# Graph attention and a mixture of experts: rows routed to their two experts instead of all rows through all eight

## The chip, the cores and the metric

One NeuronCore of a Trainium2 chip runs the whole program in one launch. The metric is the device time of one execution in microseconds, as the median of three.

## The reference

A graph of 2,500 nodes (256 features) and 80,000 edges goes through four layers, each added to its input: graph attention with 4 heads, a mixture of 8 experts of which each row uses two, graph attention with 8 heads and a dense part, and a second mixture. The layer that is changed:

```python
x = x + _L0_gnn_ref(_layernorm(x, axis=-1), src, dst, ...)
x = x + _L0_ffn_ref(_layernorm(x, axis=-1)[None], ...)[0]       # the layer that is changed
x = x + _L1_gnn_ref(_layernorm(x, axis=-1), edge_index, ...)
x = x + _L1_ffn_ref(_layernorm(x, axis=-1)[None], ...)[0]

def _moe(tokens, router_w, w1, b1, w2, b2):                     # tokens: 2500 x 256
    probs = jax.nn.softmax(tokens @ router_w.T, axis=-1)        # 8 experts
    rw, re = jax.lax.top_k(probs, 2)
    rw = rw / jnp.maximum(rw.sum(-1, keepdims=True), 1e-12)
    combine = zeros((N, 8)).at[arange(N)[:, None], re].set(rw)
    out = tokens
    for e in range(8):
        h = jax.nn.gelu(tokens @ w1[e] + b1[e], approximate=False)
        out = out + combine[:, e:e + 1] * (h @ w2[e] + b2[e])
    return out
```

## The kernel before

The nodes are padded to 2,560 rows, 20 tiles of 128, or five blocks of 512. After the first message loop one block of code normalizes the rows and transposes them, and a second one computes the router, sends every block of rows through every expert (40 turns), adds each result with its weight, zero for six experts of eight, and makes the next layer's queries, keys and values; the values go to a table in HBM. Products are done as three matmuls on a high and a low part of each operand, which ScalarE and VectorE split. Then the edge phase of the third layer begins: GpSimd gathers the table's rows for 625 tiles of 128 edges, first into a staging area while edge scores and weights are computed, then into the ring that the message loop reads. One step of that loop makes a one-hot of 4 x 128 destinations on VectorE, multiplies four gathered tiles by their weights, and TensorE sums them. The gathers can't begin before the table is written, and the message loop can't begin before the weights are done.

Of the kernel before, what the change touches and what calls it, by code (L numbers as in the profile page):

```python
# [32 lines left out]
U32 = mybir.dt.uint32  # L33
F32R = mybir.dt.float32r
# [5 lines left out]
P = 128  # L40
N = 2500
D = 256
# [48 lines left out]
ROUND = float(3 << 22)  # L91

# [21 lines left out]
@contextmanager  # L114
def steps_of(eng, first, end, step):

    assert first % step == 0 and end % step == 0
    with eng.Fori(first // step, end // step) as turn:
        yield turn * step

# [426 lines left out]


def normalize(nc, s, w, tag, loads=(), finish=None, retired=()):

    BANKS = 6
    PARTS = slice(0, 3 * SUB), slice(3 * SUB, NT)
    with ExitStack() as ctx:
        m = Phase(nc, ctx, tag)
        stats = m.sb("stats", [P, NT, 6])
        mean, gap, var, std, rstd, shift = (m.sb(n, [P, NT]) for n in ("mean", "gap", "var", "std", "rstd", "shift"))
        ps_t = [m.ps(f"ps_t{i}", [P, TB]) for i in range(BANKS)]  # L560
        loaded, chain = m.sem("loaded"), m.sem("chain")
        stats_ready, var_ready, std_ready, shift_ready = (m.sem(n) for n in ("stats_ready", "var_ready", "std_ready", "shift_ready"))
        xn_ready = [m.sem("xn_early"), m.sem("xn_late")]
        turned, copied, lows_ready = m.sem("turned"), m.sem("copied"), m.sem("lows_ready")

        with nc.Block() as block:
            finished = finish(block, m) if finish is not None else None

            @block.sync
            def _(sp):  # L570
                for dst, src in loads:
                    sp.dma_start(dst, src, allow_slow_non_contiguous=True).then_inc(loaded, 16)
                if loads:
                    sp.wait_ge(loaded, 16 * len(loads))

            @block.gpsimd
            def _(pool):
                for sem in retired:
                    pool.sem_clear(sem)

            @block.vector
            def _(dve):
                link = Chain(dve, chain)

                def statistics(tiles):

                    for a in range(tiles.start, tiles.stop):
                        if finished is not None and a == FINISH_GROUP * (a // FINISH_GROUP):
                            dve.wait_ge(finished, a // FINISH_GROUP + 1)
                        dve.bn_stats(stats[:, a, :], s.x[:, a, :]).then_inc(stats_ready, 1)  # L590

                def variance(tiles):

                    dve.wait_ge(stats_ready, tiles.stop)
                    link(dve.tensor_tensor(mean[:, tiles], stats[:, tiles, 1], stats[:, tiles, 4], ALU.add))
                    link(dve.tensor_scalar(mean[:, tiles], mean[:, tiles], 0.5, None, ALU.mult))
                    link(dve.tensor_tensor(gap[:, tiles], stats[:, tiles, 1], stats[:, tiles, 4], ALU.subtract))
                    link(dve.tensor_tensor(gap[:, tiles], gap[:, tiles], gap[:, tiles], ALU.mult))
                    link(dve.tensor_scalar(gap[:, tiles], gap[:, tiles], 0.25, LN_EPS, ALU.mult, ALU.add))
                    link(dve.tensor_tensor(var[:, tiles], stats[:, tiles, 2], stats[:, tiles, 5], ALU.add))  # L600
                    link(dve.scalar_tensor_tensor(out=var[:, tiles], in0=var[:, tiles], scalar=1.0 / D, in1=gap[:, tiles], op0=ALU.mult, op1=ALU.add))
                    dve.sem_inc(var_ready, 1)

                early, late = PARTS
                statistics(early)
                variance(early)
                statistics(slice(late.start, late.start + 2))
                dve.wait_ge(std_ready, 1)
                link(dve.reciprocal(rstd[:, early], std[:, early]))
                link(dve.scalar_tensor_tensor(out=shift[:, early], in0=mean[:, early], scalar=-1.0, in1=rstd[:, early], op0=ALU.mult, op1=ALU.mult))  # L610
                dve.sem_inc(shift_ready, 1)
                statistics(slice(late.start + 2, late.stop))
                variance(late)
                dve.wait_ge(std_ready, 2)
                link(dve.reciprocal(rstd[:, late], std[:, late]))
                for a in range(late.start, late.stop):
                    dve.tensor_scalar(s.xn[:, a, :], s.x[:, a, :], mean[:, a:a + 1], rstd[:, a:a + 1], ALU.subtract, ALU.mult).then_inc(xn_ready[1], 1)
                for i in range(NB * KB):
                    dve.wait_ge(copied, i + 1)
                    cols = slice((i // KB) * TB, (i // KB + 1) * TB)  # L620
                    low_part(dve, w.xt[1][:, i % KB, cols], ps_t[i % BANKS][:, :], w.xt[0][:, i % KB, cols]).then_inc(lows_ready, 1)

            @block.scalar
            def _(act):
                def deviation(part):
                    act.wait_ge(var_ready, part + 1)
                    act.activation(std[:, PARTS[part]], var[:, PARTS[part]], ACT.Sqrt).then_inc(std_ready, 1)

                deviation(0)
                act.wait_ge(shift_ready, 1)  # L630
                for a in range(PARTS[0].stop):
                    act.activation(s.xn[:, a, :], s.x[:, a, :], ACT.Identity, scale=rstd[:, a:a + 1], bias=shift[:, a:a + 1]).then_inc(xn_ready[0], 1)
                    if a == PARTS[0].stop - 3:
                        deviation(1)
                for i in range(NB * KB):
                    act.wait_ge(turned, i + 1)
                    high_part(act, w.xt[0][:, i % KB, (i // KB) * TB:(i // KB + 1) * TB], ps_t[i % BANKS][:, :]).then_inc(copied, 1)

            @block.tensor
            def _(pe):  # L640
                for i in range(NB * KB):
                    b, kb = i // KB, i % KB
                    if (b + 1) * SUB <= PARTS[0].stop:
                        pe.wait_ge(xn_ready[0], (b + 1) * SUB)
                    else:
                        pe.wait_ge(xn_ready[1], (b + 1) * SUB - PARTS[0].stop)
                    if i >= BANKS:
                        pe.wait_ge(lows_ready, i - (BANKS - 1))
# [583 lines left out]
def pass_messages(nc, s, block, between, g, stage, backs, tag, weight, most, acc, H, loads=()):  # L1232
# [12 lines left out]
    with ExitStack() as ctx:  # L1245
# [103 lines left out]
        def _(act):  # L1349
# [14 lines left out]
            if most is not None:  # L1364
                act.wait_ge(most_kept, len(pieces))
# [54 lines left out]
def finish_attention(block, m, s, acc, H):  # L1420
# [8 lines left out]
    def _(dve):  # L1429
# [8 lines left out]
        for i, tiles in enumerate(groups):  # L1438
            share = s.xn[:, tiles, :].rearrange("p a (h o) -> p a h o", h=H)
            dve.tensor_tensor(share, rows[:, tiles, :, 0:O], inv[:, tiles, :].unsqueeze(3).broadcast_to([P, FINISH_GROUP, H, O]), ALU.mult).then_inc(shared, 1)  # L1440
            if i >= 2:
                add_kept(i - 2)
# [1260 lines left out]
```

## Time and profile before

| | before |
|---|---|
| time, median of 3 runs | 2404.45 us (2400.48 to 2404.7) |
| span of the profiled execution | 2391.8 us (its own time is not among the three) |
| TensorE matmul busy | 1734.4 us, 73% |
| VectorE busy | 1746.7 us, 73% |
| GpSimd busy | 1369.3 us, 57% |
| ScalarE busy | 635.2 us, 27% |
| first message loop ends | 900.4 us |
| first expert matmul | 947.2 us |
| first staged gather of the third layer | 1269.2 us |
| last step of its message loop | about 2085 us |

The lower four rows are places in the profiled execution, counted from its start. Shares of busy time are averages over stages that have different limits; what the change is worth is read from the stretch where it acts.

### The profile page before, as it was taken

The page shows a single profiled execution, that of the slowest core. Times are in us where ns is not written, and L with a number is a line of the kernel's source. Part 1 is how long each engine was busy: PE and PEld are TensorE (multiplying, and loading weights), DVE is VectorE, ACT ScalarE, POOL GpSimd, SP SyncE. Part 2 cuts the span into 40 slices and gives each one's busy share as a digit, 9 for nine tenths or more (in the row PEclk, how much of TensorE's full clock was granted, in tenths as well). Part 3 has the DMA queues.
Part 4 walks back from the last instruction along what each step waited for, and adds up shares of the span by engine and source line. Part 5 has one row for each costly group of instructions (what it writes and reads, how often), then busy time and mean ns, then how long its engine had stood idle before and what let it go on. Part 6 is the DMA issues. An engine that isn't in the chain of part 4 may idle for free. (4 is left out here: it accounts for less than half of the span.)

```text
span 2391.8 us, 37962 instructions
## 1 busy us (share of the span) xinstructions
PE 1734.4 (73%) x10655; PEld 1375.4 (58%) x10655; DVE 1746.7 (73%) x2746; ACT 635.2 (27%) x1452; POOL 1369.3 (57%) x1451
## 2 busy tenths in 40 slices
PE   4697036888665664999985999404688999758498
PEld 4476024566444452899974777403466666547387
DVE  6788735899555557555674888996599999786676
ACT  4364100000000004454521333104011111125464
POOL 4777777777777772000026777778777777700060
PEclk9799578999777887899997999856899999879799
DMA  5646645666333332000005666753466666430100
GB/s 157 211 150 215 203 125 159 211 209 194 105 106 106 105 102 71 1 2 19 1 31 188 212 207 209 246 185 117 145 215 217 211 213 200 125 105 1 44 10 35
DMA packets 119979, 321.05 MB, mean 134 GB/s; under 512 B 37105, under 2 KB 62985, under 8 KB 106339
## 3 DMA queue, kind: packets, MB, share of 16 engines
q0 software_dynamic: 62304, 170.45, 24.7%
q1 hardware_dynamic: 54239, 143.57, 17.1%
q10 hardware_dynamic: 3364, 6.16, 0.8%
q8 instruction: 33, 0.54, 0.1%
q14 instruction: 39, 0.32, 0.0%
HBM read 249.14 MB, written 70.96 MB: 134 GB/s over the span
## 5 line engine op out<-in xcount | busy, mean ns | idle before, releaser
L1397 DVE TENSOR_TENSOR ms_msg<-e_ring,ms_ps_w 128x1040 f32<-128x1040 f32 (+1 forms) x352 | 438.4, 1245 | 287.1 <-SPq L1340 284.2
L1414 PE MATMUL ms_ps_m<-ms_msg,ms_pick 128*128 128x260 f32 x1408 | 404.3, 444 | 210.0 <-DVE ms_msg L1397 125.5
L972 POOL DMA_INDIRECT e_ring<-table,e_index x465 | 445.0, 957 | 141.5 <-issue 137.4
L1414 PEld LDWEIGHTS ms_ps_m<-ms_msg,ms_pick 128*128 128x128 f32 x1408 | 301.0, 222 | 313.3 <-issue 260.6
L1414 PE MATMUL ms_ps_m<-ms_msg,all_xn 128*128 128x272 f32 x1408 | 382.0, 419 | 82.3 <-issue 55.7
L972 POOL DMA_INDIRECT e_ring<-table,l_index x369 | 359.4, 974 | 114.2 <-issue 110.7
L1414 PEld LDWEIGHTS ms_ps_m<-ms_msg,all_xn 128*128 128x128 f32 x1408 | 267.1, 199 | 197.1 <-issue 148.0
L847 PE MATMUL sc_ps_e<-sc_keys,sc_hot 125*128 125x100 bf16 (+1 forms) x3840 | 293.7, 230 | 22.3 <-DVE all_xn L792 19.6
L1014 POOL DMA_INDIRECT w_staged<-table,l_stage_index x256 | 262.1, 1024 | 81.6 <-issue 66.3
L847 PEld LDWEIGHTS sc_ps_e<-sc_keys,sc_hot 125*128 125x128 bf16 x3840 | 256.1, 98 | 71.7 <-DVE all_xn L792 25.1
L792 DVE TENSOR_REDUCE all_xn<-sc_ps_e 128x800 f32 (+1 forms) x240 | 235.5, 984 | 15.2 <-PE sc_ps_e L847 11.8
L750 ACT ACTIVATE sc_rows<-sc_ps_b 125x512 bf16<-125x512 f32 x320 | 173.1, 595 | 254.7 <-PE sc_ps_b L835 227.5
L1014 POOL DMA_INDIRECT e_ring<-table,e_stage_index x160 | 163.5, 1022 | 48.5 <-issue 43.2
L673 POOL DMA_INDIRECT line<-all_score,graph_first_edge x20 | 19.5, 976 | 297.9 <-DVE all_score L1901 293.3
L1355 ACT ACTIVATE ms_ps_w<-all_xn 128x16 f32 x176 | 33.0, 187 | 572.1 <-DVE ms_msg L1397 571.2
L1392 DVE TENSOR_TENSOR all_acc<-all_acc,ms_ps_m 128x260 f32 (+1 forms) x352 | 151.4, 430 | 2.1 <-PE ms_ps_m L1414 1.3
L1355 ACT ACTIVATE ms_ps_w<-e_weight 128x32 f32 x176 | 35.4, 201 | 388.8 <-DVE ms_msg L1397 376.6
L835 PE MATMUL sc_ps_b<-sc_pair,sc_which 128*128 (+1 forms) x320 | 100.7, 400 | 46.5 <-DMA sc_pair<-src_pair 39.4
L1383 DVE SCALAR_TENSOR_TENSOR ms_pick<-graph_dst_col,graph_tile_base,ms_ps_lane 128x512 f32<-128x512 f32 x176 | 131.1, 745 | 0.8 <-DVE all_acc L1371 0.8
L1383 DVE SCALAR_TENSOR_TENSOR all_xn<-graph_dst_col,graph_tile_base,ms_ps_lane 128x512 f32<-128x512 f32 x176 | 131.6, 748 | 0.0
L141 DVE TENSOR_TENSOR moe_hidden_low<-all_acc,moe_hidden_high 128x512 fp32r<-128x512 f32 x80 | 55.0, 692 | 88.7 <-ACT moe_hidden_high L136 88.4
L2411 POOL TENSOR_TENSOR all_xn<-all_xn,last_b 128x256 f32<-128x256 f32 x20 | 19.4, 1007 | 175.3 <-DVEq L2353 175.3
(463 smaller groups left out, 3029.2 us busy)
## 6 DMA issues: line engine op xcount, KB each, us to landing
ahead<-w_staged SPq DMA_DIRECT2D x32, 1056.0 KB, 4.5
e_ring<-ahead SPq DMA_DIRECT2D x32, 1056.0 KB, 5.1
ahead<-e_ring SPq DMA_DIRECT2D x20, 1040.0 KB, 4.4
e_ring<-ahead SPq DMA_DIRECT2D x20, 1040.0 KB, 5.1
e_ring<-table,e_index POOLq DMA_INDIRECT x465, 2.8
e_ring<-table,l_index POOLq DMA_INDIRECT x369, 2.8
w_staged<-L_ffn_w SPq DMA_DIRECT2D x2, 2048.0 KB
w_staged<-table,l_stage_index POOLq DMA_INDIRECT x256
```

The lines of the kernel that those rows point to most:

```text
L141: return dve.tensor_tensor(low, value, high.bitcast(F32), ALU.subtract)
L750: act.activation(rows[0:KEYS, q, half * HALF:(half + 1) * HALF], ps_b[(2 * q + half) % 4][0:KEYS, :], ACT.Copy).then_inc(rows_kept, 1)
L792: dve.tensor_reduce(edge[:, bass.ds(it * ITEM + sub * SL, SL), :], found, AX.X, ALU.max).then_inc(picked, 1)
L835: pe.matmul(ps_b[(2 * i + half) % 4][:, :], which[:, :], b[:, i, half * HALF:(half + 1) * HALF], start=True, stop=True).then_inc(spread, 1)
L847: mm = pe.matmul(ps_e[lane][:, t * SLOT:t * SLOT + C], hot[0:KEYS, q % HOTS, cols], keys[0:KEYS, part, :, :].rearrange("p g h -> p (g h)") ...
L972: pool.indirect_dma_start(out=g.ring[:, slot * QUAD + i // GT, i % GT, :], out_offset=None, in_=s.table[:, :], in_offset=bass.IndirectOffs ...
L1014: pool.indirect_dma_start(out=stage.rows[:, b, t, :], out_offset=None, in_=s.table[:, :], in_offset=bass.IndirectOffsetOnAxis(ap=stage.ind ...
L1355: act.activation(ps_w[q % COPIES][:, 0:GT * H].rearrange("p (t h) -> p t h", h=H), weight[:, bass.ds(group * GT, GT), :], ACT.Copy).then_i ...
L1383: dve.scalar_tensor_tensor(out=pick[:, b, :, :], in0=s.dst_col[:, bass.ds(group * GT, GT)].unsqueeze(2).broadcast_to([P, GT, P]), scalar=s ...
L1392: dve.tensor_tensor(into, into, ps_m[(q - LATE) % DEPTH][:, 0:W], ALU.add).then_inc(added, 1)
L1397: dve.tensor_tensor(msg[:, b, :, 0:R].rearrange("p t (h o) -> p t h o", h=H), ring[:, bass.ds(slot, 1), :, :].rearrange("p a t (h o) -> p ...
L1414: mm = pe.matmul(ps_m[b][:, 0:W], pick[:, b, t, :], msg[:, b, t, :], start=t == 0, stop=t == GT - 1)
```

## The change

The two blocks of code between the message loops become one, `routed_experts`. Each block of 512 rows is normalized and transposed, its router logits are computed, each row's two experts are chosen, and the row's place in each expert's region of a buffer in HBM comes from ranks that TensorE counts with a triangular matrix. GpSimd scatters the rows there, 40 indirect transfers. A table of at most 27 tiles of 256 rows, in rounds over the experts, is computed at run time; each tile is loaded, transposed, put through its one expert and stored. GpSimd gathers the two answers of each row back, 40 transfers, and sums three of the five blocks itself, VectorE the other two. The values of the next layer now come before all node scores, and 3 batches of staged gathers stand before the scatters of the scores, which stood ahead of all gathers. The buffer of answers is filled with a constant during the first message loop, by four transfers that ScalarE issues. In the message loop of the third layer two of the four one-hots of a step are made on ScalarE, as relu(1 - |lane - destination|).

```diff
+        offset = m.sb("offset", [P, GT])
+        one = m.sb("one", [P, 1])
+        gap = m.sb("gap", [P, GT - OURS, P]) if OURS < GT else None
...
+                if OURS == GT:
+                    (group,) = step_values(ENG.Activation, n, slice(2, 3), (NG - 1,), (False,))
+                else:
+                    tile, group = step_values(ENG.Activation, n, slice(1, 3), (NT - 1, NG - 1), (False, False))
+                    act.activation(offset[:, OURS:GT], s.dst_col[:, bass.ds(group * GT, GT)][:, OURS:GT], ACT.Identity,
+                                   scale=-1.0, bias=s.tile_base[:, bass.ds(tile, 1)]).then_inc(offset_set, 1)
                 if later(fixed, COPIES):
                     act.wait_ge(msg_ready, n - (COPIES - 1))
                 act.activation(ps_w[q % COPIES][:, 0:GT * H].rearrange("p (t h) -> p t h", h=H), weight[:, bass.ds(group * GT, GT), :],
                                ACT.Copy).then_inc(weight_set, 1)
+                if OURS < GT:
+                    act.wait_ge(offset_set, n + 1)
+                    for t in range(OURS, GT):
+                        wide = act.activation(gap[:, t - OURS, :], s.lane_row[:, :], ACT.Abs, bias=offset[:, t:t + 1])
+                    wide.then_inc(gap_set, 1)
                 if TAILS:
                     if later(fixed, DEPTH):
                         act.wait_ge(summed, n - (DEPTH - 1))
                     act.activation(msg[:, b, :, R:W], most[:, bass.ds(group * GT, GT), :], ACT.Copy).then_inc(tail_ready, 1)
+                if OURS < GT:
+                    act.wait_ge(gap_set, n + 1)
+                    act.activation(pick[:, b, OURS:GT, :], gap[:, :, :], ACT.Relu, scale=-1.0, bias=one[:, 0:1]).then_inc(late_pick_ready, 1)
...
+            if most is None:
+                rows = 8 * SENT_ROWS // ANSWER_FILLS
+                for i in range(ANSWER_FILLS):
+                    into = s.answered[i * rows:(i + 1) * rows, :].rearrange("(p r t) d -> p r (t d)", p=P, t=2)
+                    act.dma_start(into, s.low_fill[:, 0:2 * D].unsqueeze(1).broadcast_to([P, into.shape[1], 2 * D])).then_inc(s.answers_filled, 16)
...
-                    dve.scalar_tensor_tensor(out=pick[:, b, :, :], in0=s.dst_col[:, bass.ds(group * GT, GT)].unsqueeze(2).broadcast_to([P, GT, P]),
-                                             scalar=s.tile_base[:, bass.ds(tile, 1)], in1=lane_row.unsqueeze(1).broadcast_to([P, GT, P]),
+                    dve.scalar_tensor_tensor(out=pick[:, b, 0:OURS, :], in0=s.dst_col[:, bass.ds(group * GT, GT)][:, 0:OURS].unsqueeze(2).broadcast_to([P, OURS, P]),
+                                             scalar=s.tile_base[:, bass.ds(tile, 1)], in1=lane_row.unsqueeze(1).broadcast_to([P, OURS, P]),
                                              op0=ALU.subtract, op1=ALU.is_equal).then_inc(pick_ready, 1)
...
+                if OURS < GT:
+                    pe.wait_ge(late_pick_ready, n + 1)
...
-def experts_and_features(nc, s, w, acc, qkv_loads, score, parts, stage, H):
+def routed_experts(nc, s, w, acc, loads, late_loads, score, parts, stage, H, retired):
 
     X = 8
-    O = D // H
+    H0 = 4
+    O, O0 = D // H, D // H0
     V_BUFS = 3
-    PARTS = slice(0, 3 * SUB), slice(3 * SUB, NT)
-    last_turn = X * NB
+    TT = 2 * P
+    TILES = (2 * NP + X * (TT - 1)) // TT
+    ROUNDS = NP // TT
+    XR = X * ROUNDS
+    assert XR <= P and SENT_ROWS == NP + TT
+    DUMMY = X * SENT_ROWS
+    BEGUN = 3
+    BY_POOL = 3
+    EARLY_TILE = 20
+    assert X * 2 <= EARLY_TILE - 2
+    blocks = [slice(b * SUB, (b + 1) * SUB) for b in range(NB)]
...
+                for b in range(NB):
+                    pool.wait_ge(slots_ready, b + 1)
+                    for a in range(b * SUB, (b + 1) * SUB):
+                        for i in range(2):
+                            pool.indirect_dma_start(out=s.sent[:, :], out_offset=bass.IndirectOffsetOnAxis(ap=slot[:, i, a:a + 1], axis=0),
+                                                    in_=s.xn[:, a, :], in_offset=None).then_inc(sent, 16)
+                pool.wait_ge(needed_ready, 1)
+                pool.wait_ge(share_ready, 1)
+                for b in range(NB):
+                    _, (tiles_needed,) = nc.values_load_multi_w_load_instructions(
+                        needed[0:1, b:b + 1], engines=[ENG.Pool], min_val=0, max_val=TILES,
+                        skip_runtime_bounds_check_because="the number of tiles that a block's rows went to")
+                    pool.wait_ge(own_added, b + 1)
+                    pool.wait_ge(answered, tiles_needed)
+                    if b > BY_POOL:
+                        pool.wait_ge(combined, SUB * b)
+                    for q in range(SUB):
+                        a = b * SUB + q
+                        for i, rows in enumerate((s.xn[:, a, :], back[:, q, :])):
+                            pool.indirect_dma_start(out=rows, out_offset=None, in_=s.answered[0:DUMMY, :],
+                                                    in_offset=bass.IndirectOffsetOnAxis(ap=slot[:, i, a:a + 1], axis=0)).then_inc(returned, 16)
+                    if b >= BY_POOL:
+                        continue
+                    pool.wait_ge(returned, 16 * 2 * SUB * (b + 1))
+                    for q in range(SUB):
+                        a = b * SUB + q
+                        pool.tensor_scalar(s.xn[:, a, :], s.xn[:, a, :], top[:, a:a + 1], None, ALU.mult).then_inc(weighed, 1)
+                        pool.tensor_scalar(back[:, q, :], back[:, q, :], top2[:, a:a + 1], None, ALU.mult).then_inc(weighed, 1)
+                    for q in range(SUB):
+                        a = b * SUB + q
+                        pool.wait_ge(weighed, 2 * (a + 1))
+                        pool.tensor_tensor(s.xn[:, a, :], s.xn[:, a, :], back[:, q, :], ALU.add).then_inc(combined_first, 1)
+                    for q in range(SUB):
+                        a = b * SUB + q
+                        pool.wait_ge(combined_first, a + 1)
+                        pool.tensor_tensor(s.x[:, a, :], s.x[:, a, :], s.xn[:, a, :], ALU.add).then_inc(combined, 1)
+                    pool.wait_ge(combined, SUB * (b + 1))
+                stage.begun = BEGUN
+                all_rows_out(pool)
+                gather_ahead(pool, s, stage)
                 for a in range(NT):
                     if a % SUB == 0:
                         pool.wait_ge(score_ready, a // SUB + 1)
                     place_score(pool, s.lines[1], s.first_edge, score, a, s.scattered["sc1"])
-                stage.begun = 1
-                all_rows_out(pool)
-                gather_ahead(pool, s, stage)
...
+                sp.wait_ge(table_ready, 1)
+                sp.wait_ge(fills_in, 16 * (X + 1))
+                sp.wait_ge(sent, 16 * 2 * NT)
+                for q in range(3):
+                    load(q)
+                for q in range(TILES):
+                    if q + 3 < TILES:
+                        load(q + 3)
+                    sp.wait_ge(y_kept, q + 1)
+                    if q >= 1:
+                        passed(q - 1)
+                    sp.dma_start(tile_rows(s.answered, table_value(ENG.SP, 0, q, DUMMY)),
+                                 answer[:, q % 3, :, :].rearrange("p t d -> p (t d)")).then_inc(stored[q % 3], 16)
+                passed(TILES - 1)
...
+                def ranks(b):
+                    pe.wait_ge(mask_ready, b + 1)
+                    if b >= 2:
+                        pe.wait_ge(slots_ready, b - 1)
+                    out = ps_r[b % 2][:, 0:SUB * X]
+                    behind = b * SUB + SUB - 1
+                    pe.matmul(out, tri[:, :], mask[:, blocks[b], :].rearrange("p a x -> p (a x)"), start=True, stop=False)
+                    for a in range(behind):
+                        q0 = max(a + 1 - b * SUB, 0)
+                        t = pe.matmul(out[:, q0 * X:].rearrange("p (a x) -> p a x", x=X), ones[:, :],
+                                      mask[:, a, :].unsqueeze(1).broadcast_to([P, SUB - q0, X]), start=False, stop=a == behind - 1)
+                    t.then_inc(ranked, 1)
...
+                def turn_tile(q):
+                    pe.wait_ge(got_in[q % 3], 16 * (q // 3 + 1))
+                    if q >= 2:
+                        pe.wait_ge(tile_low, q - 1)
+                    for kb in range(KB):
+                        for t in range(2):
+                            last = pe.transpose(ps_x[q % 2][:, kb * TT + t * P:kb * TT + (t + 1) * P], got[:, q % 3, t, kb * P:(kb + 1) * P], s.ident[:, :])
+                    last.then_inc(tile_turned, 1)
+
+                def up(q):
+                    pe.wait_ge(tile_low, q + 1)
+                    pe.wait_ge(w1_low, q + 1)
+                    if q >= 2:
+                        pe.wait_ge(hidden_kept, (q - 1) * KB)
+                    for f in range(KB):
+                        part = [w1[i][:, q % 2, :, f * P:(f + 1) * P] for i in range(2)]
+                        split_products(pe, ps_h[q % 2][f][:, 0:TT],
+                                       [((part[0][:, kb, :], part[1][:, kb, :]), (rows_high[:, q % 2, kb, :], rows_low[:, q % 2, kb, :]))
+                                        for kb in range(KB)]).then_inc(hidden_sum, 1)
+
+                def down(q):
+                    e = table_value(ENG.PE, 1, q, X - 1)
+                    pe.wait_ge(hidden_ready, q + 1)
+                    if q >= 2:
+                        pe.wait_ge(y_kept, q - 1)
+                    part = [w2[i][:, bass.ds(e, 1), :, :].rearrange("p e k f -> p (e k) f") for i in range(2)]
+                    for t in range(2):
+                        rows = slice(t * P, (t + 1) * P)
+                        y = split_products(pe, ps_y[q % 2][:, t * D:(t + 1) * D],
+                                           [((hidden_high[:, q % 2, f, rows], hidden_low[:, q % 2, f, rows]), (part[0][:, f, :], part[1][:, f, :]))
+                                            for f in range(KB)])
+                    y.then_inc(y_ready, 1)
+
+                pe.wait_ge(table_ready, 1)
+                pe.wait_ge(weight_lows, X)
+                turn_tile(0)
+                turn_tile(1)
+                up(0)
+                for q in range(TILES):
+                    if q + 2 < TILES:
+                        turn_tile(q + 2)
+                    if q + 1 < TILES:
+                        up(q + 1)
+                    down(q)
...
+                def w1_high_part(q):
+                    e = table_value(ENG.Activation, 1, q, X - 1)
+                    if q >= 2:
+                        act.wait_ge(hidden_sum, (q - 1) * KB)
+                    high_part(act, w1[0][:, q % 2, :, :].rearrange("p k f -> p (k f)"), w.w1[:, bass.ds(e, 1), :, :].rearrange("p e k f -> p (e k f)")).then_inc(w1_high, 1)
+                    return e
+
+                def activated(q, e):
+                    for f in range(KB):
+                        act.wait_ge(hidden_sum, q * KB + f + 1)
+                        if q >= 2:
+                            act.wait_ge(hidden_ready, q - 1)
+                        act.activation(hidden[:, q % 2, f, :], ps_h[q % 2][f][:, 0:TT], ACT.Gelu,
+                                       bias=w.b1[:, bass.ds(e, 1), f:f + 1].rearrange("p e f -> p (e f)")).then_inc(hidden_kept, 1)
+                    act.wait_ge(hidden_kept, (q + 1) * KB)
+                    if q >= 2:
+                        act.wait_ge(y_ready, q - 1)
+                    high_part(act, hidden_high[:, q % 2, :, :].rearrange("p k t -> p (k t)"), hidden[:, q % 2, :, :].rearrange("p k t -> p (k t)")).then_inc(hidden_split, 1)
...
+                def choose(b):
+                    tiles, wide = blocks[b], [P, SUB, X]
+                    flat = lambda t: t[:, tiles, :].rearrange("p a x -> p (a x)")
+                    down8 = s.down8[:, :].unsqueeze(1).broadcast_to(wide)
+                    dve.wait_ge(exp_ready, b + 1)
+                    link(dve.tensor_reduce(total[:, tiles], prob[:, tiles, :], AX.X, ALU.add))
+                    link(dve.reciprocal(total[:, tiles], total[:, tiles]))
+                    link(dve.tensor_tensor(prob[:, tiles, :], prob[:, tiles, :], total[:, tiles].unsqueeze(2).broadcast_to(wide), ALU.mult))
+                    first_of_largest(dve, link, prob[:, tiles, :], down8, first[:, tiles, :], rank[:, tiles], top[:, tiles], wide)
+                    link(dve.scalar_tensor_tensor(out=flat(rest), in0=flat(first), scalar=-2.0, in1=flat(prob), op0=ALU.mult, op1=ALU.add))
+                    first_of_largest(dve, link, rest[:, tiles, :], down8, second[:, tiles, :], rank[:, tiles], top2[:, tiles], wide)
+                    dve.tensor_tensor(flat(mask), flat(first), flat(second), ALU.add).then_inc(mask_ready, 1)
+
+                def slots(b):
+                    tiles, wide = blocks[b], [P, SUB, X]
+                    dve.wait_ge(ranked, b + 1)
+                    link(dve.tensor_tensor(place[:, :, :], ps_r[b % 2][:, 0:SUB * X].rearrange("p (a x) -> p a x", x=X),
+                                           region[:, :].unsqueeze(1).broadcast_to(wide), ALU.add))
+                    dve.tensor_tensor(first[:, tiles, :], first[:, tiles, :], place[:, :, :], ALU.mult)
+                    link(dve.tensor_tensor(second[:, tiles, :], second[:, tiles, :], place[:, :, :], ALU.mult))
+                    dve.tensor_reduce(slot_f[:, 0, tiles], first[:, tiles, :], AX.X, ALU.add)
+                    link(dve.tensor_reduce(slot_f[:, 1, tiles], second[:, tiles, :], AX.X, ALU.add))
+                    dve.tensor_copy(slot[:, :, tiles], slot_f[:, :, tiles]).then_inc(slots_ready, 1)
...
+                for b in range(NB + 1):
+                    if b < NB:
+                        dve.wait_ge(shared, b + 1)
+                        statistics(b, stats_ready)
+                    if b + 1 < NB:
+                        finish(b + 1)
+                    if b < NB:
+                        variance(b, stats_ready, first_gap)
+                    if b >= 1:
+                        shift_logits(b - 1)
+                    if b < NB:
+                        offsets(b, std_ready, shift_ready)
+                    if b >= 1:
+                        choose(b - 1)
+                        slots(b - 1)
...
+                for q in range(TILES):
+                    if q + 2 < TILES:
+                        expert_of.append(w1_low_part(q + 2))
+                        tile_low_part(q + 2)
+                    if q + 1 < TILES:
+                        hidden_low_part(q + 1)
+                    keep_answer(q, expert_of[q])
+                    if q < NB:
+                        dve.tensor_tensor(s.x[:, blocks[q], :], s.x[:, blocks[q], :], s.xn[:, blocks[q], :], ALU.add).then_inc(own_added, 1)
+                    elif q < NB + 3:
+                        qkv_low(q - NB)
+                    elif q == EARLY_TILE:
+                        dve.wait_ge(combined, SUB)
+                        statistics(0, stats2_ready)
+                        variance(0, stats2_ready, second_gap)
+                        offsets(0, std2_ready, shift2_ready)
...
+                def combine(b):
+                    dve.wait_ge(returned, 16 * 2 * SUB * (b + 1))
+                    for q in range(SUB):
+                        a = b * SUB + q
+                        dve.scalar_tensor_tensor(out=s.x[:, a, :], in0=s.xn[:, a, :], scalar=top[:, a:a + 1], in1=s.x[:, a, :],
+                                                 op0=ALU.mult, op1=ALU.add).then_inc(late_first, 1)
+                    for q in range(SUB):
+                        a = b * SUB + q
+                        dve.wait_ge(late_first, a - BY_POOL * SUB + 1)
+                        dve.scalar_tensor_tensor(out=s.x[:, a, :], in0=back[:, q, :], scalar=top2[:, a:a + 1], in1=s.x[:, a, :],
+                                                 op0=ALU.mult, op1=ALU.add).then_inc(combined, 1)
...
+                norm(1)
+                for i in range(3):
+                    dve.wait_ge(stored[i], 16 * len(range(i, TILES, 3)))
+                column = spare[:, 1024:1024 + V_BUFS * SUB * (D + H)].rearrange("p (g o) -> p g o", o=O + 1)
+                dve.memset(column[:, :, O:O + 1], 1.0).then_inc(ones_set, 1)
+                offsets(1, std2_ready, shift2_ready)
+                for b in range(NB):
+                    lows(b)
+                    if b + 2 < NB:
+                        norm(b + 2)
+                        offsets(b + 2, std2_ready, shift2_ready)
+                    if b == 0:
+                        dve.wait_ge(ones_set, 1)
+                    values(b)
...
+        s.sent, s.answered = (scratch(name, [8 * SENT_ROWS + 2 * P, D]) for name in ("sent", "answered"))
...
-            normalize(nc, s, w, "ln1", loads, finish=lambda block, m: finish_attention(block, m, s, acc, 4), retired=retired)
-            s.retired = list(Phase.used)
+            routed_experts(nc, s, w, acc, loads, late_loads, score, parts, rows[1], H, retired)
+            s.spent = list(Phase.used)
             Phase.used.clear()
-            experts_and_features(nc, s, w, acc, qkv_loads, score, parts, rows[1], H)
         edge_layer(nc, s, "1", parts, score, acc, H, True, rows)
```

## Rows read from the trace of the kernel before

**Rows 1.** Window by window, in experts: stretch, length, busy time (instructions), granted clock, DMA.

```profile
1020.00:1080.00 60.00, 60.00 (x384) 54.34 (x383) 34.22 (x69) 28.90 (x47) 0.00 (x0) 1.00 0.06 19
1080.00:1140.00 60.00, 60.00 (x385) 54.42 (x384) 33.27 (x67) 31.13 (x50) 0.00 (x0) 1.00 0.01 3
```

**Rows 2.** The timeline: start, length, engine, line, operation; first expert matmul, last scatter, first gather.

```profile
947.22 0.50 PE L150 MATMUL moe_ps_h<-w_xt_high,moe_w_high 128*128 128x512 f32 x1
...
1266.53 0.97 POOL L673 DMA_INDIRECT line<-all_score,graph_first_edge  x1 [0.30 <-issue]
...
1269.19 0.99 POOL L1014 DMA_INDIRECT w_staged<-table,l_stage_index  x1 [0.82 <-POOL l_stage_index L1005]
```

**Rows 3.** The page's groups of instructions: busy and mean, then idle time before them.

```profile
L972 POOL DMA_INDIRECT e_ring<-table,l_index x369 | 359.4, 974 | 114.2 <-issue 110.7
...
L1014 POOL DMA_INDIRECT w_staged<-table,l_stage_index x256 | 262.1, 1024 | 81.6 <-issue 66.3
...
L1383 DVE SCALAR_TENSOR_TENSOR all_xn<-graph_dst_col,graph_tile_base,ms_ps_lane 128x512 f32<-128x512 f32 x176 | 131.6, 748 | 0.0
```

More of the change, by code:

```diff
@@ L119, in steps_of, with number_ranges, clear_spent, _ @@
         yield turn * step
+def number_ranges(sems):
+    numbers = sorted(sem.num for sem in sems)
+    firsts = [n for n in numbers if n - 1 not in numbers]
+    lasts = [n for n in numbers if n + 1 not in numbers]
+    return [range(first, last + 1) for first, last in zip(firsts, lasts)]
+def clear_spent(block, s):
+    @block.sync
+    def _(sp):
+        for numbers in number_ranges(s.spent):
+            sp.sem_clear(numbers)
+        sp.sem_inc(s.boundary, 1)
+    for engine in (block.tensor, block.scalar, block.vector, block.gpsimd):
+        @engine
+        def _(eng):
+            eng.wait_ge(s.boundary, 1)
+            eng.sem_inc(s.passed_boundary, 1)
 class Chain:
@@ L546, in _ @@
                 last.then_inc(ids_turned, 1)
-def normalize(nc, s, w, tag, loads=(), finish=None, retired=()):
-    BANKS = 6
-    PARTS = slice(0, 3 * SUB), slice(3 * SUB, NT)
[L556 to L648, printed above, removed]
-                    for q in range(SUB):
-                        t = pe.transpose(ps_t[i % BANKS][:, q * P:(q + 1) * P], s.xn[:, b * SUB + q, kb * P:(kb + 1) * P], s.ident[:, :])
-                    t.then_inc(turned, 1)
@@ new lines, in _, with load @@
+                for e in range(X):
+                    _, (count,) = nc.values_load_multi_w_load_instructions(
+                        held_int[0:1, e:e + 1], engines=[ENG.SP], min_val=0, max_val=NP,
+                        skip_runtime_bounds_check_because="an expert gets no more rows than there are")
+                    sp.dma_start(tile_rows(s.sent, count + e * SENT_ROWS), zeros).then_inc(fills_in, 16)
+                def load(q):
+                    row = table_value(ENG.SP, 0, q, DUMMY)
+                    if q >= 3:
+                        sp.wait_ge(tile_turned, q - 2)
+                    sp.dma_start(got[:, q % 3, :, :].rearrange("p t d -> p (t d)"), tile_rows(s.sent, row)).then_inc(got_in[q % 3], 16)
@@ L1567, in down @@
[L1567 to L1575 removed]
+                pe.wait_ge(router_in, 16)
@@ new lines, in _ @@
+                dve.wait_ge(cleared, 1)
+                with nc.allow_low_precision(reason="counts of up to four are exact"):
+                    link(dve.tensor_reduce(per_block[:, :, :], mask[:, :, :].rearrange("p (b a) x -> p b x a", a=SUB), AX.X, ALU.add))
+                dve.sem_inc(per_block_ready, 1)
+                dve.wait_ge(rows_turned, 1)
+                link(dve.tensor_copy(of_round[:, :], ps_n[0:XR, 0:3]))
+                dve.sem_inc(rows_kept, 1)
+                dve.wait_ge(weight_highs, X)
```

758 lines of the change are left out of this document (403 added, 355 removed).

## The prediction

> The change acts between the two message loops. Before, that stretch is a sequence: eight experts over all rows from 947.2 us with TensorE busy throughout, the next layer's features, then the first staged gather at 1269.2 us [rows 1, 2]. From there GpSimd issues 625 gathers with hardly a pause, 343.7 + 473.6 = 817 us with their gaps [rows 3]; VectorE and TensorE come close in the message loop, but GpSimd's stream sets its end. So what counts is when that stream starts, and what is put into it.
>
> Removed: of 8 experts for each row two are needed, 27 tiles of 256 rows. A turn (36 matmuls on 512 rows) took 5.6 us, 384 in 60 us [rows 1]; a tile's 24 shorter matmuls make 3.7 us, with four transposes and waits 4.6 us, 125 us in all, against 40 turns. Added in front: choice, ranks and slots in blocks, by my estimate 14 us a block on VectorE, and the last eight scatters at 1.28 us each, as gathers take [rows 3]: first tile near 993 us instead of 947. Tiles end near 1118. Added behind: 40 gathers back, partly under the tiles, then the last block's combination, normalization and values: table out near 1180, 88 us earlier. Twenty score scatters (25 us), before it until now [rows 2], fall inside the stream, so its end moves by about 60 us. The half one-hots on ScalarE shorten a 0.75 us operation [rows 3] of an engine that is not last: 5 us at most. The fill of the answer buffer, 23 MB under the first layer's messages, may cost as much.
>
> Sum: 2404 - 60 = 2345 us. It would end slower if GpSimd's round trip per block (eight gathers and its own sums, 25 us) and tiles of 6 us ran one after another: table at 1290, 2450 us.
>
> I predict 2345 us, 2300 to 2390; chances 0.88 faster, 0.03 same, 0.09 slower.

## The result and the profile after

| | before | after |
|---|---|---|
| time, median | 2402.47 us (2387.31 to 2404.7, 4 runs) | 2364.67 us (2363.74 to 2384.09, 4 runs) |
| ratio after to before | | 0.9879, 95% interval 0.9835 to 0.9923 |
| span of the profiled execution | 2391.8 us | 2363.2 us |
| last message of the first loop | 896.6 us | 912.2 us |
| first expert matmul | 947.2 us | 1004.7 us |
| last row block of the values' table sent off | 1264.9 us | 1193.2 us |
| last node score | 1262.2 us | 1228.5 us |
| first staged gather of the third layer | 1269.2 us | 1197.9 us |
| first step of its message loop | 1658.0 us | 1639.8 us |
| last of its 625 gathers | 2099.0 us | 2069.9 us |
| last step of its message loop (the "about 2085 us" given for before is too low) | 2102.9 us | 2073.6 us |
| rest of the program behind the last gather | 292.9 us | 293.3 us |

The kernel became faster by 1.2% by the ratio, some 29 us, and the two profiled executions differ by 28.6 us. The medians lie 38 us apart: each leaves out one execution that lies 13 to 20 us nearer to the other kernel. The lower rows hold the whole difference. The first message loop ends 15.6 us later. From its last message to the first staged gather the program takes 285.8 us instead of 372.6, 86.9 us less. From the first to the last of the 625 gathers it takes 872.0 us instead of 829.8, 42.2 us more. 15.6 - 86.9 + 42.2 = -29.1 us, and what follows is unchanged (+0.4 us).

A gather here is one indirect transfer that GpSimd issues, its row of the timeline the time for which GpSimd is busy with it. A staged gather is one of the 256 that go to the staging area first. A lookup is the fetching of edge scores by TensorE in the edge phase; its times below are those of VectorE's operation that takes each result.

The page of the kernel after, its groups of instructions (busy and mean, then idle time before them), shows the gathers that [rows 3] showed of before:

```profile
L893 POOL DMA_INDIRECT e_ring<-table,l_index x369 | 353.1, 957 | 114.4 <-issue 111.2
L935 POOL DMA_INDIRECT w_staged<-table,l_stage_index x256 | 267.3, 1044 | 104.6 <-issue 59.2
...
L1335 DVE SCALAR_TENSOR_TENSOR all_xn<-graph_dst_col,graph_tile_base,ms_ps_lane 128x256 f32<-128x256 f32 x176 | 84.0, 477 | 0.3
```

With their gaps the gathers of the message loop took 467.5 us instead of 473.6. The staged ones have 104.6 us of idle time before them instead of 81.6, of which only 59.2 is GpSimd's own gap between instructions. VectorE's one-hot fell from 748 to 477 ns.

Window by window in the expert stretch (stretch, length, busy time with instructions, granted clock, DMA share, GB/s), where [rows 1] showed TensorE at 60 of 60 us:

```profile
1040.00:1090.00 50.00, 37.33 (x280) 35.45 (x280) 28.28 (x45) 27.16 (x50) 22.36 (x25) 0.93 0.41 128
1090.00:1140.00 50.00, 36.51 (x243) 35.28 (x244) 25.96 (x43) 26.31 (x48) 38.09 (x42) 0.83 0.39 122
```

TensorE is now idle a quarter of the time there, at 0.93 and 0.83 of the clock instead of 1.00: 28 matmuls and transposes a tile, 280 in 50 us, so 5.0 us a tile. The view of waits, TensorE, 1015 to 1140 us (total, times, longest), says for what:

```profile
PE moe_bank L1676 <- DMA all_acc<-sent: 27.7, 15, 3.9
PE moe_bank L176 <- DVE w1f_rows_low L167: 3.8, 1, 3.8
```

It waits for the next tile's rows to come in from HBM, 27.7 of 125 us.

The change also altered the order behind the experts. Before, the last node score and the last rows of the table came together:

```profile
1262.15 0.18 DVE L1901 TENSOR_SCALAR all_score<-all_score 128x32 f32<-128x32 f32 x1
...
1264.90 0.36 SPq L1545 DMA_DIRECT2D table<-all_acc  x1
```

After, the table's last rows leave 35.3 us ahead of the last score:

```profile
1193.15 0.36 SPq L1593 DMA_DIRECT2D table<-all_acc  x1
...
1228.46 0.18 DVE L2124 TENSOR_SCALAR all_score<-all_score 128x32 f32<-128x32 f32 x1
```

So the 86.9 us have two parts. From the end of the first message loop to the last node score it takes 316.3 us instead of 365.6: 49.3 us less, by the routing. The other 38 us come from the new order. That is read from places in the two traces; no run keeps one without the other.

GpSimd's timeline shows the fetching of the answers, block by block (the first gather of each of the five), and the start of the staged gathers, where [rows 2] has 1269.19:

```profile
1050.40 0.99 POOL L1520 DMA_INDIRECT all_xn<-answered,moe_slot  x1 [54.31 <-SPq L1573]
...
1089.86 1.02 POOL L1520 DMA_INDIRECT all_xn<-answered,moe_slot  x1 [11.89 <-SPq L1573]
...
1117.38 1.02 POOL L1520 DMA_INDIRECT all_xn<-answered,moe_slot  x1 [1.09 <-issue]
...
1145.89 1.02 POOL L1520 DMA_INDIRECT all_xn<-answered,moe_slot  x1 [1.10 <-issue]
...
1162.40 0.95 POOL L1520 DMA_INDIRECT all_xn<-answered,moe_slot  x1 [6.73 <-DVE all_x L2066]
...
1197.94 0.98 POOL L935 DMA_INDIRECT w_staged<-table,l_stage_index  x1 [0.80 <-POOL l_stage_index L926]
...
1252.53 0.97 POOL L594 DMA_INDIRECT line<-all_score,graph_first_edge  x1 [0.30 <-issue]
1261.91 2.38 POOL L935 DMA_INDIRECT w_staged<-table,l_stage_index  x1 [8.42 <-SPq L138]
...
1293.78 0.94 POOL L935 DMA_INDIRECT w_staged<-table,l_stage_index  x1 [19.46 <-PE sc_ps_e L768]
```

Up to the second block GpSimd waits for tiles (54.31 and 11.89 us); from 1089.86 us to the gathers of the fourth it hardly waits, a round of gathers, landing and sums taking 27.5 to 28.5 us. Behind the fifth it waits 24.66 us for the table's last rows. Three things make the stream of staged gathers longer than before: 20 score scatters (1228.3 to 1253.5 us, 25.5 us with their gaps), 8.42 us at the border of the two blocks of code, where it stood 3.78 us before, and 19.46 us in which GpSimd waits for a score lookup. The last is a pacing that the code has on both sides: a batch of gathers may not start before a given number of lookups is done. Before, lookups and gathers began within 30 us of each other and GpSimd stood only 0.89 us there; now 24 gathers have run ahead of the scatters, and the first lookup comes 85 us behind the first gather.

The timeline of ScalarE and VectorE at the start of the first message loop, after:

```profile
287.00 0.65 ACTq L1308 DMA_DIRECT2D answered<-l_low_fill  x1
287.69 12.74 ACTq L1308 DMA_DIRECT2D answered<-l_low_fill  x1
300.45 26.34 ACTq L1308 DMA_DIRECT2D answered<-l_low_fill  x1
326.82 16.54 ACTq L1308 DMA_DIRECT2D answered<-l_low_fill  x1
...
345.40 1.24 DVE L1349 TENSOR_TENSOR ms_msg<-e_ring,ms_ps_w 128x1040 f32<-128x1040 f32 x1 [49.51 <-ACT ms_ps_w L1287]
```

and before:

```profile
315.43 1.24 DVE L1397 TENSOR_TENSOR ms_msg<-e_ring,ms_ps_w 128x1040 f32<-128x1040 f32 x1 [20.37 <-SPq L1340]
```

Issuing the four fills of the answer buffer holds ScalarE's instruction stream for 56.36 us, though the first of the four takes only 0.65 us; the loop needs ScalarE for its weights and starts 30 us later. The ring is then full, and GpSimd's gathers stop for 21.75 us, until 354.2 us. Half of the delay is caught up by 900 us.

### The profile page after: what moved, and what is told of

It is laid out like the page before. It is cut to its first block and busy times, and to the rows that moved or that the text cites. A ratio compares the mean times of both kernels' runs of the same rounds, so it can differ in the third digit from the quotient of the medians.

```text
span 2363.2 us, 38672 instructions
## 1 busy us (share of the span) xinstructions
PE 1577.8 (67%) x9941; PEld 1284.0 (54%) x10019; DVE 1667.0 (71%) x2748; ACT 826.1 (35%) x2126; POOL 1464.3 (62%) x1570
## 5 line engine op out<-in xcount | busy, mean ns | idle before, releaser
L893 POOL DMA_INDIRECT e_ring<-table,e_index x465 | 440.2, 947 | 163.0 <-issue 137.1
L1368 PE MATMUL ms_ps_m<-ms_msg,all_xn 128*128 128x272 f32 x1408 | 364.3, 420 | 89.4 <-issue 71.1
L893 POOL DMA_INDIRECT e_ring<-table,l_index x369 | 353.1, 957 | 114.4 <-issue 111.2
L1368 PEld LDWEIGHTS ms_ps_m<-ms_msg,all_xn 128*128 128x128 f32 x1408 | 273.2, 201 | 180.3 <-issue 126.4
L935 POOL DMA_INDIRECT w_staged<-table,l_stage_index x256 | 267.3, 1044 | 104.6 <-issue 59.2
L756 PE MATMUL sc_ps_b<-sc_pair,sc_which 128*128 (+1 forms) x242 | 82.3, 399 | 83.6 <-DMA sc_pair<-src_pair 66.4
L1292 ACT ACTIVATE ms_gap<-graph_lane_row,ms_offset 128x128 f32<-128x128 f32 x352 | 119.8, 387 | 0.0
L708 DVE TENSOR_SCALAR sc_hot<-sc_rows,all_node_of 125x1024 bf16<-125x1024 bf16 x160 | 81.1, 508 | 33.8 <-PE sc_ps_e L768 29.1
L1300 ACT ACTIVATE all_xn<-ms_gap,ms_one 128x256 f32<-128x256 f32 x176 | 89.5, 508 | 0.0
L1335 DVE SCALAR_TENSOR_TENSOR all_xn<-graph_dst_col,graph_tile_base,ms_ps_lane 128x256 f32<-128x256 f32 x176 | 84.0, 477 | 0.3
```

The costliest lines, as they stand in the source:

```text
L893: pool.indirect_dma_start(out=g.ring[:, slot * QUAD + i // GT, i % GT, :], out_offset=None, in_=s.table[:, :], in_offset=bass.IndirectOffs ...
L935: pool.indirect_dma_start(out=stage.rows[:, b, t, :], out_offset=None, in_=s.table[:, :], in_offset=bass.IndirectOffsetOnAxis(ap=stage.ind ...
L1292: wide = act.activation(gap[:, t - OURS, :], s.lane_row[:, :], ACT.Abs, bias=offset[:, t:t + 1])
L1300: act.activation(pick[:, b, OURS:GT, :], gap[:, :, :], ACT.Relu, scale=-1.0, bias=one[:, 0:1]).then_inc(late_pick_ready, 1)
L1335: dve.scalar_tensor_tensor(out=pick[:, b, 0:OURS, :], in0=s.dst_col[:, bass.ds(group * GT, GT)][:, 0:OURS].unsqueeze(2).broadcast_to([P, O ...
L1368: mm = pe.matmul(ps_m[b][:, 0:W], pick[:, b, t, :], msg[:, b, t, :], start=t == 0, stop=t == GT - 1)
```

## The experiments

All five are edits of the kernel after, timed in three rounds against the kernel before on the same chip. The median of the kernel before was 2392.20 us beside the first four and 2388.14 us beside the last, 2402.47 us beside the kernel after: compare the ratios, or the microseconds of the first four with each other. The kernel after was not timed again beside them; the second of them, which changed neither the time nor the place of the last gather, can stand for it (2364.43 us, 2363.61 to 2367.58).

| edit | time | ratio to before, 95% interval | first gather | last lookup | first step | last gather |
|---|---|---|---|---|---|---|
| (kernel after) | 2364.67 | 0.9879 (0.9835 to 0.9923) | 1197.9 | 1502.3 | 1639.8 | 2069.9 |
| one batch ahead of the scatters | 2363.66 | 0.9870 (0.9826 to 0.9914) | 1202.8 | 1480.6 | 1618.2 | 2066.6 |
| no pacing by lookups | 2364.43 | 0.9882 (0.9851 to 0.9912) | 1200.1 | 1503.6 | 1641.0 | 2069.8 |
| smaller answer buffer | 2346.29 | 0.9801 (0.9767 to 0.9835) | 1180.8 | 1485.4 | 1623.4 | 2054.7 |
| four one-hots on VectorE | 2370.76 | 0.9906 (0.9873 to 0.9940) | 1202.2 | 1506.4 | 1643.3 | 2080.2 |
| 24 tiles | 2361.44 | 0.9885 (0.9848 to 0.9923) | 1193.7 | 1498.6 | 1636.1 | 2064.9 |

The five columns behind the ratio are places in each profiled execution, in us.

**One batch of gathers ahead of the scatters instead of three.**

```diff
-    BEGUN = 3
+    BEGUN = 1
```

> One number changed in the kernel after: one batch of 8 staged gathers instead of three (24) stands ahead of the scatters of the node scores; the other 16 gathers follow in the edge phase. In the trace of the kernel after GpSimd's scatters end at 1253.5 us although the last score is made at 1228.5 us, and the other engines enter the edge phase only then; the first score lookup of the edge phase comes at 1279 us, and GpSimd then stands 19.5 us at 1294 us waiting for a lookup. Theory A (the start of the edge phase, which waits for the last scatter, sets the rest): scatters end near 1235 us, lookups and message loop start 15 to 18 us earlier, time 2364 - 16 = 2348 us. Rival B (the stream of gathers as such sets the rest, as the prediction had it): 16 gathers of 1.25 us leave the time in which they ran ahead, so the kernel is not faster and up to 20 us slower, 2364 to 2384 us.

Measured: 0.9870 against 0.9879, no difference. Scatters ended at 1238.6 us, the last lookup came 21.7 us earlier and the message loop began 21.7 us earlier, as theory A had it; and the last gather came only 3.3 us earlier, as rival B had it. The message loop that started earlier waited longer for rows. So the start of the edge phase sets the start of the loop, and GpSimd's stream sets its end. Inside the stream the 19.5 us at the pacing gate were gone, as GpSimd came to it later against the lookups. From first to last gather it took 863.7 us instead of 872.0: 19.5 us less at the gate, 1.9 us more at the border of the blocks, and 8.8 us more in one gather that stood 9.71 us; and the first gather came 4.9 us later, though the edit changes nothing ahead of it. Without that shift and that one gather the last gather would have come 17 us earlier than in the kernel after, so this trace does not show that the edit is worth nothing. So B has the outcome but not its reason, the price of 16 gathers: gathers and scatters follow each other with the same 0.30 us between them in either order. The four times of this kernel lie from 2352.76 to 2368.91 us; how much of the missing gain such stalls take in each is open. The gather that stood for 9.71 us, in this kernel's timeline among VectorE's operations on the weights:

```profile
1583.57 3.02 DVE L1145 SCALAR_TENSOR_TENSOR all_xn<-all_xn 128x640 f32<-128x640 f32 x4
1583.58 9.71 POOL L935 DMA_INDIRECT w_staged<-table,l_stage_index  x1 [0.31 <-issue]
1586.51 3.02 DVE L1145 SCALAR_TENSOR_TENSOR all_acc<-all_acc 128x640 f32<-128x640 f32 x4
1589.45 3.02 DVE L1146 TENSOR_TENSOR all_acc<-all_acc,all_xn 128x640 f32<-128x640 f32 x4
```

It starts 10 ns after a run of twelve VectorE operations and ends 0.8 us after it (1592.47, 1593.29).

**No pacing.**

```diff
-                if isinstance(turn, int) and (turn == 0 or turn * each + items <= late):
+                if H == 8 or isinstance(turn, int) and (turn == 0 or turn * each + items <= late):
                     return False
```

> In the kernel after, GpSimd's staged gathers of the third layer no longer wait for the progress of the score lookups (first layer unchanged). It stood 19.5 us at that wait at 1294 us. If the stream of gathers alone sets the end of the message loop, it ends up to 19 us earlier: 2345 us. If the start of the message loop, which hangs on lookups and weights, sets it, the gathers wait later at the full ring instead and nothing moves: 2360 to 2366 us. If the wait keeps the gathers' traffic off the lookups, the lookups slow down and the time grows.

Measured: 0.9882, no difference, and the last gather at the same place. Most of the wait did not vanish, it moved: 19.5 us at the first gate became 12.1 us at another, and the first 192 gathers themselves took 4.1 us longer. GpSimd's timeline of this kernel:

```profile
1505.36 0.94 POOL L935 DMA_INDIRECT w_staged<-table,l_stage_index  x1 [12.05 <-DVE all_xn L713]
```

Behind the pacing stands a second gate, for the last round of staged gathers, which opens when all lookups are taken (the last at 1503.6 us). The 20 us that GpSimd gains at the first gate it mostly loses at the second. The lookups did not slow down: 217.9 us from first to last, 219.1 in the kernel after.

**A smaller answer buffer.**

```diff
-SENT_ROWS = NP + 2 * P
+SENT_ROWS = 8 * P
```

(and the bound on an expert's count of rows, 2,560 to 768)

> In the kernel after, each expert's region in HBM has 1,024 rows instead of 2,816 (no expert gets more than 768 rows in these inputs), so that the fill of the answer buffer, issued by ScalarE at the start of the first message loop, is 8.4 MB instead of 23 MB. In the trace after, ScalarE is held 55.7 us by three of the four issues, the first message step comes at 345.4 us instead of 315.4 us, GpSimd's gathers stand 21.8 us, and the first message loop ends 15.6 us later than before. Theory: the issue holds ScalarE, hence the loop; at a third of the size it fits nearly into the 28 us in which ScalarE has nothing to do there, the loop starts near 316 us, and the time falls by 13 to 16 us, to about 2350 us. Rival: the later end comes from the 23 MB competing with the gathers or from other parts of the block, then a start 25 us earlier gives back less than 5 us.

Measured: 0.9801 against 0.9879, and 15.2 us in the last gather. ScalarE's timeline of this kernel, and VectorE's first message:

```profile
288.54 18.21 ACTq L1308 DMA_DIRECT2D answered<-l_low_fill  x4
...
320.76 1.24 DVE L1349 TENSOR_TENSOR ms_msg<-e_ring,ms_ps_w 128x1040 f32<-128x1040 f32 x1 [23.36 <-SPq L1267]
```

A third of the bytes, a third of the issue time, and the loop's first message waits for landed rows again, as in the kernel before. The first loop's last message came at 892.2 us, 20.0 us earlier than in the kernel after. Beside the two edits above, timed in the same rounds, the time is 17 to 18 us shorter. The edit cuts the traffic too, but by the trace of the kernel after the fill had landed at 369 us, and the loop's first message had waited 49.51 us for ScalarE: what cost was the hold of ScalarE by the issue. The rival's "less than 5 us" falls.

**All four one-hots on VectorE.**

```diff
-    OURS = GT // 2 if TAILS else GT
+    OURS = GT
```

> In the kernel after, VectorE makes all four one-hots of a step of the third layer's message loop again (ScalarE none); the routing stays. Theory: the loop waits for GpSimd's gathers (waits of 6 us for landed rows stand in the trace on both sides), so VectorE's shorter operation (0.48 instead of 0.75 us) buys 0 to 5 us: 2364 to 2370 us. Rival: the 10 us by which message loop and gathers gained beyond their earlier start of 18.6 us come from the one-hots, then 2374 us or more.

Measured: 0.9906, whose interval overlaps that of the kernel after. Beside the kernel without pacing, in the same rounds, it took 6 us more, 2370.76 us (2367.89 to 2382.53, 6 runs) against 2364.43 (2363.61 to 2367.58). The last gather came 10.3 us later, which looked like the rival. But 4.2 us of it were there at the first gather, before any one-hot of this loop, and 5 us are one gather that took 6.01 us beside VectorE's clearing of the accumulator (which took 4.59 us; in the kernel after the gathers beside it took 0.94 and 0.95 us):

```profile
1631.92 6.01 POOL L893 DMA_INDIRECT e_ring<-table,l_index  x1 [0.30 <-issue]
```

From the 400th gather to the last it takes 286.9 us here, 286.8 in the kernel after. Windows of this kernel, and then of the kernel after, deep in the loop:

```profile
1900.00:2000.00 100.00, 94.93 (x366) 65.78 (x367) 99.42 (x139) 16.60 (x92) 74.81 (x84) 1.00 0.66 214
```

```profile
1900.00:2000.00 100.00, 88.77 (x365) 65.77 (x366) 88.04 (x139) 74.46 (x275) 74.84 (x84) 1.00 0.66 214
```

VectorE goes from 99.42 to 88.04 us busy and ScalarE from 16.60 to 74.46, and in both kernels VectorE makes 139 instructions in 100 us: the loop goes no faster. The trace is of a run of 2376 us; why the runs near 2370.5 us are 6 us longer than those of the kernel without pacing no trace shows, so up to some 6 us may still belong to the one-hots.

**24 tiles instead of 27.**

```diff
-    TILES = (2 * NP + X * (TT - 1)) // TT
+    TILES = 24
```

> One number changed in the kernel after: the expert part runs 24 tiles instead of 27. For these inputs the rows fill 24 tiles exactly, and the last three of the 27 hold no row. In the trace after, a tile takes 5.0 us (26 tiles from 1010.2 to 1139.6 us); GpSimd fetches the answers block by block, is busy without a pause from 1089.9 us (block two, released by tile 16) to 1172 us (last block), and the last table row leaves at 1193.5 us. Theory A: from tile 16 on GpSimd's round trips set the table, the three empty tiles lie beside them; table and time move by less than 5 us (2360 to 2366 us). Rival B: VectorE and TensorE can begin the next layer's values only when all tiles are through, so the three tiles are on the path and the time falls by 10 to 15 us (2350 to 2354 us).

Measured: 0.9885, no difference; the first gather 4.3 us earlier for three tiles of 5.0 us. The size of that is uncertain: from the first loop's last message to the first gather it takes 280.9 us here, and 285.8 to 290.9 us in the other five, whose code is the same up to there but for the size of the buffer. Theory A fits best: behind tile 16 mostly GpSimd's round trips, not the tiles, set the table.

## Why the prediction was right in direction and too large

The forecast was 2345 us, 60 us faster, within 2300 to 2390; measured were 2364.67 us and 38 us by the medians, 29 us by the ratio and by the two profiled executions. Main cause of the gain: each row goes through two experts instead of eight, so from the end of the first message loop to the next layer's last node score it takes 316.3 us instead of 365.6, 49.3 us less. GpSimd's stream of 625 gathers, which sets the end of the third layer's message loop, starts even 71.3 us earlier (1197.9 instead of 1269.2 us), because the table of values that it reads now leaves ahead of the scores. But 42.2 us of that were lost again inside the stream.

- *"GpSimd's stream sets the end of the loop, so what counts is when it starts and what is put into it."* Right. The case that tests it: with one batch of gathers ahead of the score scatters instead of three, the message loop began 21.7 us earlier and its last gather came 3.3 us earlier. The time did not move (ratio to before 0.9870 against 0.9879). Its working added the 625 gathers up to 817 us; from first to last they took 829.8 us, as index copies stand among them.
- *The table 88 us earlier.* Size nearly right: the stretch from the first loop's last message to the first gather is shorter by 86.9 us. The forecast did not say what makes it up. 49.3 us are the routing, up to the last node score. The other 38 us are the new order, values before scores: the last rows of the table were sent off 2.7 us behind the last score before, and 35.3 us ahead of it after. By the clock of the run the first gather came only 71.3 us earlier, because the stretch began 15.6 us later. Inside, the tiles took 5.0 us instead of the 4.6 estimated (TensorE waited 27.7 of 125 us for the next tile's rows), but they hardly counted after the sixteenth: without the three empty tiles the first gather came 4.3 us earlier, for 15 us of tiles. GpSimd's round per block (eight gathers, landing, sums) took 27.5 to 28.5 us, where 25 were assumed, and did not stand one after another with the tiles, as the case against had it.
- *The fill of the answer buffer "may cost as much" as 5 us.* This is the first term that was mis-sized. It was priced as traffic, and it cost as issue: the four transfers held ScalarE for 56.4 us, the message loop started at 345.4 instead of 315.4 us, and ended 15.6 us later. With a buffer of 1,024 instead of 2,816 rows an expert the issue took 18.2 us, the loop ended 20.0 us earlier, and the ratio to before was 0.9801 instead of 0.9879.
- *"Twenty score scatters (25 us) fall inside the stream, so its end moves by about 60 us."* This is the second. The scatters took 25.5 us, as said. But the stream also waits on other work: it stood 8.4 us at the border of the two blocks of code, 4.6 more than before, and 19.5 us at the gate that ties the gathers to the score lookups, which begin only after the last scatter (first lookup 1283.2 us, 55 us after the last node score at 1228.5; before 1298.5, 36 us after 1262.2). Without the pacing gate it stood 12.1 us at the next gate, which waits for the last lookup, and the time stayed (0.9882). Scatters, border and gate are 49.3 us more than before, and the first 192 gathers themselves took 6.7 us more (195.5 instead of 188.8; why is open). Small differences aside it comes to 42.2 because two stalls of GpSimd beside VectorE in the kernel before (a gather of 8.57 us, an index copy of 5.71) did not come up, 13.1 us, and that was luck.
- *The half one-hots on ScalarE, 5 us at most.* Right for the pace, open within some 6 us for the time. VectorE's operation fell from 748 to 477 ns and the pace of the loop did not change (286.8 us for the last 225 gathers with half the one-hots on ScalarE, 286.9 with all on VectorE). With all four back on VectorE the ratio was 0.9906, and its interval reaches 0.9873. In the profiled run 9 of 10.3 us of later end were there before the loop, or in one stalled gather; the medians of that edit and of the one without the pacing gate, timed together, lie 6 us apart.

The sum of the trace: +15.6 (fill) - 86.9 (routing 49, order 38) + 42.2 (scatters, gate, border, longer gathers, less two stalls) = -29.1 us at the last gather, -28.6 us in the span. The forecast's own terms, 88 less 25 us, with fill and one-hots cancelling, make 63; the fill's 15.6 us, 17 us more in the stream and 1 us at the table are the gap.

The new order, taken by itself, seems to have bought nothing. An estimate from these traces: with gathers behind the last scatter as before, 7 us after the last score, and a stream of 829.8 us as before, the last gather would come near 1228.5 + 7 + 829.8 = 2065 us; it came at 2069.9. No run tests this.

The measured time lies inside the range, but the range of 2300 to 2390 us reached almost from no change to nearly twice the change forecast. The chances were too sure: the gain is clear of noise, but at 1.2% half of the 2.5% forecast, and if "same" means within 2% of the kernel before, it had been given 0.03.

## What to carry to other kernels

When a stage is made shorter, follow the engine whose stream sets the end downstream: ask at what it will stand once it starts earlier, gates that it hardly met until now among them, and move with it what opens them. Work that filled that engine's waits, as the scatters between the scores did, costs its full time once it is moved into the stream. Price a large transfer also by the time for which its issue holds the engine that issues it, here 56.4 us: cut its bytes, which gave 20 us back at the end of the loop, or, what no run here tries, put it on an engine that the next stage doesn't need. Work handed from a busy engine to an idle one did not quicken the loop that a third engine paces.

## What the runs showed of the hardware

- The issue of four equal transfers that fill 23 MB of HBM from SBUF with rows of 2 KB held ScalarE's instruction stream 56.36 us; of 8.4 MB, 18.21 us. That is 2.4 and 2.2 us for each MB. It is no cost of each transfer by itself: the first of the four held ScalarE 0.65 us in both kernels, and the later ones 12.74, 26.34 and 16.54 us with 23 MB. That would fit a queue that takes more only as the earlier transfers, which landed 26.6 to 50.7 us after their issue, move on. No run shows this, nor tells bytes from the number of rows, which fell together.
- A gather that GpSimd issues takes 0.95 us as a rule. Single ones stood far longer beside VectorE's work on SBUF: 9.71 us beside a run of twelve operations, with its end 0.8 us after the run's (1593.29 and 1592.47 us); 8.57 us in the kernel before, beside the same twelve, with its end 0.8 us after theirs; 6.01 us beside the clearing of 128x5440 elements that took 4.59 us, with its end 1.5 us after. Others beside operations of 128x640 elements took 1.16 us, and beside the same clearing 0.95 us. The Trainium skill, "SBUF — State Buffer", section "SBUF: two separate sides", says that GpSimd is shut out of the port that it shares with VectorE while VectorE runs an operation in a mode that uses two ports, and can't write a transfer's descriptors until it ends. The ends of the long gathers, shortly behind the end of VectorE's work, look like such a lock. But no trace here shows in which mode VectorE's operations ran, and others beside the same clearing lose nothing, so the cause is not shown. Which of them a kernel meets changes with a shift of a few microseconds, so 5 to 9 us between two variants of it can be this alone.
